# Residual rows of the output tiles by transposing DMAs and two additions instead of identity matmuls

### What does this kernel compute?

```python
W = weights[condition]
y = jnp.einsum('bct,bcd->bdt', x, W)
...
h = jnp.einsum('bsd,nrd->nbsr', y, lora_A)
coef = (SCALE * lora_weights)[:, None, None]
lora_out = jnp.einsum('nbsr,nor->bso', h, lora_B * coef)
base = jnp.einsum('bsd,od->bso', y, W) + bias
x = x + (base + lora_out)
```

### What does the change do?

X3 is laid out tile by tile, so that the 8 blocks (2 halves by 4 channel blocks) of 128x128 of one tile stand side by side. For each tile a transposing DMA on SyncE's queue turns them (128 x 1024 fp16, 256 KB) into `rows3`, four buffers that lie in the memory of the weights Wc. VectorE adds the high and the low rows into the tile's output buffer (fp32), Pool adds the bias row there, and VectorE's last operation adds the scaled PSUM bank. The eight identity matmuls of each tile and the fp16 identity go.

```diff
-        X3 = sb("X3", [128, NP, KD, NB4, 4 * T], fp16)
-        id16 = sb("id16", [128, 128], fp16)
+        X3 = sb("X3", [128, NB4, NP, KD, 4 * T], fp16)
...
+        rows3 = Wc[:, :, :, :].rearrange("p s k n -> p (s k n)").rearrange("p (i m n) -> p i m n", i=4, m=NP * KD)
...
+            def turn_result(t):
+                if t >= 4:
+                    sp.wait_ge(sem["rows_summed"], t - 3)
+                sp.dma_start_transpose(rows3[:, t % 4], X3[:, t].rearrange("p s k n -> p (s k n)")).then_inc(sem["x3_turned"][t % 4], 16)
+
+            sp.wait_ge(sem["x3_lo"], NCH * KD)
+            for t in range(4):
+                turn_result(t)
             for t in range(NB4):
+                if t + 4 < NB4:
+                    turn_result(t + 4)
                 sp.wait_ge(sem["o_ready"], t + 1)
                 sp.dma_start(out[4 * t:4 * t + 4].rearrange("b d n -> d b n"), osb[:, t % 4, :]
                              ).then_inc(sem["stored"][t % 4], 16)
...
+            pl.wait_ge(ld["bias"], 16)
+            for t in range(NB4):
+                pl.wait_ge(sem["rows_summed"], t + 1)
+                G.tensor_tensor(osb[:, t % 4, :], osb[:, t % 4, :], bb3[:, :], ALU.add).then_inc(sem["rows_biased"], 1)
...
-            v.wait_ge(ld["bias"], 16)
-
...
-            lo(0)
+            def row_sum(t):
+                v.wait_ge(sem["x3_turned"][t % 4], 16 * (t // 4 + 1))
+                if t >= 4:
+                    v.wait_ge(sem["stored"][t % 4], 16 * (t // 4))
+                part = rows3[:, t % 4].rearrange("p (s k) n -> p s (k n)", s=NP)
+                TT(osb[:, t % 4, :], part[:, 0], part[:, 1], A).then_inc(sem["rows_summed"], 1)
+
+            lo(0), row_sum(0)
             for t in range(NB4):
                 if t + 1 < NB4:
-                    lo(t + 1)
+                    lo(t + 1), row_sum(t + 1)
                 v.wait_ge(sem["m_ready"], t + 1)
-                if t >= 4:
-                    v.wait_ge(sem["stored"][t % 4], 16 * (t // 4))
-                STT(osb[:, t % 4, :], ZB[t % 2][:, :], 1.0 / SBD, bb3[:, :], Mu, A).then_inc(sem["o_ready"], 1)
+                v.wait_ge(sem["rows_biased"], t + 1)
+                STT(osb[:, t % 4, :], ZB[t % 2][:, :], 1.0 / SBD, osb[:, t % 4, :], Mu, A).then_inc(sem["o_ready"], 1)
...
-                mm3(ZB[t % 2][:, :], lambda a: BD[:, a, t, :], lambda b: phl[:, t % 2, b, :], True, False)
-                for k in range(KD):
-                    for s in range(NP):
-                        last = mm(ZB[t % 2][:, 128 * k:128 * k + 128], X3[:, s, k, t, :], id16[:, :], False,
-                                  k == KD - 1 and s == NP - 1)
-                last.then_inc(sem["m_ready"], 1)
+                mm3(ZB[t % 2][:, :], lambda a: BD[:, a, t, :], lambda b: phl[:, t % 2, b, :], True, True
+                    ).then_inc(sem["m_ready"], 1)
```

More of the change, by code:

```diff
@@ L139, in build @@
         asn = Wf[:, :, :, :].rearrange("p s k n -> p (s k n)").bitcast(fp32)
-        stage = [X3[:, i // 2, 0:KD].rearrange("p k t n -> p (k t n)").bitcast(fp32)[
+        stage = [X3[:, 8 * (i // 2):8 * (i // 2) + 8].rearrange("p t s k n -> p (t s k n)").bitcast(fp32)[
             :, 2048 * (i % 2):2048 * (i % 2) + 2048].rearrange("p (k n) -> p k n", k=KD) for i in range(4)]
@@ L226, in build @@
             "ex_ready h2_ready hw_ready hw_turned hw_hi hw_lo r_ready x3_sum x3_hi x3_lo "
-            "bd_ready p_ready p_hi p_lo m_ready o_ready").split()}
+            "bd_ready p_ready p_hi p_lo m_ready o_ready rows_summed rows_biased").split()}
         sem["x_loaded"] = [semaphore(f"x_loaded{k}") for k in range(KD)]
@@ L232, in build @@
         sem["toep"] = [semaphore(f"toep{i}") for i in range(2)]
+        sem["x3_turned"] = [semaphore(f"x3_turned{i}") for i in range(4)]
         sem["stored"] = [semaphore(f"stored{i}") for i in range(4)]
@@ L243, in x3 @@
         def x3(s, o, c):
-            return X3[:, s, o, :, bass.ds(c * (HC * 4), HC * 4)].rearrange("p t (h b) -> p t h b", b=4)
+            return X3[:, :, s, o, bass.ds(c * (HC * 4), HC * 4)].rearrange("p t (h b) -> p t h b", b=4)
         def bc(ap, shape, axis):
@@ L781, in _ @@
             clipped_weight(0)
-            step(TS(id16[:, :], ident, SBD, None, Mu))
             step(V.tensor_copy(idb[:, :], ident))
@@ L1501, in project @@
                         pe.wait_ge(sem["x3_lo"], (NCH - 1) * KD + (k + 1))
-                    last = mm3(YB[t % 2][:, :], lambda a: X3[:, a, k, t, :], lambda b: W3[:, b, k, :],
+                    last = mm3(YB[t % 2][:, :], lambda a: X3[:, t, a, k, :], lambda b: W3[:, b, k, :],
                                k == 0, k == KD - 1)
```

### What does the profiler show before the change?

The page is one execution under the profiler, slowest core; times in us unless marked ns, Lnnn a source line. Parts: engine busy times, 40 slices in busy tenths (PEclk is TensorE's granted clock), DMA queues, the critical chain, the costliest instruction groups (busy, mean ns, idle before and its releaser), DMA issues.

```text
span 470.3 us, 8312 instructions
## 1 busy us (share of the span) xinstructions
PE 422.3 (90%) x3304; PEld 229.4 (49%) x3304; DVE 326.7 (69%) x738; ACT 185.2 (39%) x297; POOL 64.9 (14%) x76
## 2 busy tenths in 40 slices
PE   0469968789888999999999999999998999999996
PEld 0436423544464553547455445546553555355553
DVE  7895497687998638699767869976778643533332
ACT  3667337463427653024661302456312143311111
POOL 0000158001111300020220002036700000000000
PEclk9997959899999999999999999999999999999999
DMA  7976804362200001230000220001030000012112
GB/s 239 422 237 211 257 18 139 99 220 91 89 3 1 1 1 67 97 106 3 2 0 1 90 89 0 0 0 52 13 115 0 1 1 1 0 56 80 69 68 89
DMA packets 18863, 35.62 MB, mean 76 GB/s; under 512 B 2800, under 2 KB 4880, under 8 KB 18192
## 3 DMA queue, kind: packets, MB, share of 16 engines
q1 hardware_dynamic: 17680, 32.84, 20.1%
q0 software_dynamic: 1152, 2.36, 1.7%
HBM read 30.92 MB, written 4.28 MB: 75 GB/s over the span
## 4 chain that ended last, share of the span: by engine, by line
PE 56%; DVE 30%; ACT 7%; issue 6%; DMA 0%; DVEq 0%
PE out L1145 25%; PE row L1145 9%; PE out L1138 5%; PE row L1253 4%; PE misc L1145 4%; PE row L1138 4%; DVE small L804 2%; DVE mid L856 2%; DVE row_tiles L812 2%; DVE row_tiles L811 2%; DVE row_tiles L797 2%; DVE mid L857 2%; DVE mid L967 2%; DVE mid L920 2%; PE turned L1138 1%
## 5 line engine op out<-in xcount | busy, mean ns | idle before, releaser
L467 ACT ACTIVATE row_tiles<-row_tiles,cst,small 128x512 f32<-128x512 f32 x32 | 25.9, 809 | 53.6 <-DVE small L806 53.6
L1145 PE MATMUL out<-mid,M 128*128 128x512 f16 x192 | 44.3, 380 | 2.7 <-DVE mid L876 2.3
L1145 PE MATMUL row<-row_tiles,X 128*128 128x512 f16 x192 | 44.4, 379 | 1.1 <-DVE X L972 1.1
L1145 PE MATMUL out<-mid,Wc 128*128 128x512 f16 x192 | 43.3, 379 | 2.3 <-DVE mid L920 2.3
L1145 PE MATMUL out<-mid,Wf 128*128 128x512 f16 x192 | 43.7, 379 | 0.0
L1145 PE MATMUL out<-Wqk,mid 128*128 128x512 f16 x192 | 43.1, 379 | 0.2 <-DVE mid L940 0.2
L1253 PE MATMUL row<-toeplitz,x_in_chunk 128*64 128x512 f32 (+3 forms) x256 | 36.8, 440 | 0.0
L1122 DVE SCALAR_TENSOR_TENSOR toeplitz<-row,toeplitz 128x512 f16<-128x512 f32 x16 | 11.1, 692 | 37.0 <-ACT toeplitz L634 37.0
L339 POOL TENSOR_TENSOR small<-small,cst 128x1 f32<-128x1 f32 x16 | 7.2, 452 | 195.4 <-DVE small L801 195.4
L347 POOL TENSOR_TENSOR row_tiles<-row_tiles,b_row 128x512 f32<-128x512 f32 x16 | 21.0, 1318 | 73.0 <-DVE row_tiles L846 72.9
L1145 PEld LDWEIGHTS out<-mid,M 128*128 128x128 f16 x192 | 17.8, 98 | 26.9 <-DVE mid L876 5.7
(11 more groups left out here) (258 smaller groups left out, 787.2 us busy)
## 6 DMA issues: line engine op xcount, KB each, us to landing
toeplitz<-s_kernels SPq DMA_DIRECT2D x16, 512.0 KB, 3.6
x_in_chunk<-xT SPq DMA_DIRECT2D x16, 256.0 KB, 3.5
out<-mid SPq DMA_DIRECT2D x16, 256.0 KB, 2.4
X<-w SPq DMA_DIRECT2D x2, 1024.0 KB, 9.6
mid<-masks_p SPq DMA_DIRECT2D x2, 1024.0 KB, 13.0
mid<-masks_n SPq DMA_DIRECT2D x2, 1024.0 KB, 15.0
Wf<-AsN SPq DMA_DIRECT2D x1, 1024.0 KB, 7.6
X<-Wc SPq DMA_DIRECT2D x1, 1024.0 KB, 8.0
```

The source lines that it names most:

```text
L467: A(YM[:, j, :], YM[:, j, :], Id, bias=magic, scale=scale[:, j:j + 1]).then_inc(done, 1)
L1145: last = P.matmul(o, lhsT(a), rhs(b), start=start and n == 0, stop=stop and n == NP)
```

### How fast was the old version?

| | before |
|---|---|
| time, median of 3 runs | 472.31 us (470.35 to 472.56) |
| time of the profiled execution | 472.12 us |
| its span in the trace | 470.3 us |
| TensorE matmul, busy | 422.3 us (90%) |
| VectorE, busy | 326.7 us (69%) |
| ScalarE, busy | 185.2 us (39%) |
| Pool, busy | 64.9 us (14%) |
| DMA queue q1 (all but gathers), share of 16 engines | 20.1% |
| granted TensorE clock, mean | 0.978 of full |

### What was predicted before the run?

TensorE was taken to bound the final stage; removing 0.45 us in each of 16 tiles gives 472.3 - 7.2 = 465.1 us with everything added hidden. Predicted 465.5 us, range 463.5 to 482 us; faster 0.62, same 0.06, slower 0.32.

### Faster or slower?

Change in run time: -0.84%.

| | before | after |
|---|---|---|
| time, median of 6 runs each | 471.33 us (469.75 to 472.98) | 467.45 us (465.55 to 468.13) |
| time of the profiled execution | 472.12 us | 465.55 us |
| its span in the trace | 470.3 us | 463.7 us |
| first projection of the last stage to the end of the span | 62.05 us | 56.53 us |

The ratio is 0.9916, 95% interval 0.9891 to 0.9941: 3.9 us faster, between 2.8 and 5.1 us. The stage of the output tiles alone became 5.52 us shorter (470.3 - 408.25 against 463.7 - 407.17).

A forecast was written before the change was run, and what follows sets the result against it.

The forecast's parts named there:

- its sum of 465.1 us: Whole kernel: 472.3 - 7.2 = 465.1 us, if the transposes and additions are all hidden.
- It is on the chain in every tile.: Final stage: the eight identity matmuls, 0.45 us, are on the chain in each of 16 tiles; removal gains 7.2 us.
- Neither is waited for by TensorE closely: Final stage: VectorE's and Pool's added 128x512 additions don't hold TensorE closely; a bank is needed again only two tiles later.
- hidden if one takes under 3.24 us: Final stage: transposes of 256 KB, four buffers, have some 9 us to land and 3.24 us each in throughput.
- a rival with 4.8 us and 490 us: Final stage: each transpose occupies its queue 4.8 us, 77 us from 408 us on; ends near 490 us; slower had 0.32.
- A third VectorE operation of about 0.69 us: Final stage: VectorE's added 128x512 addition per tile makes about 2.1 us of a tile's 3.24 us.
- Pool's 1.32 us: Final stage: Pool's added 128x512 addition per tile takes 1.32 us; Pool is otherwise idle there.

### Why was the prediction right in direction and too large?

**The main cause.** TensorE sets the pace of the last stage, and eight identity matmuls of 0.45 us stood on its chain in each output tile. They are gone, and a tile takes 3.24 us in place of 3.69. It is shown from both sides. With the identity matmuls left out of the kernel before, and nothing in their place, the stage took 55.4 us against 62.05 us. With them put back into the changed kernel, beside all transposes and additions, it took 62.8 us against 56.5 us, and the time returned to that of before (ratio 1.0005, 0.9980 to 1.0029).

**Time and range.** Forecast were 465.5 us and a range of 463.5 to 482 us; the time was 467.45 us. The gain was given as 7.2 us, and the measured one is 3.9 us (2.8 to 5.1). The miss in time, 2.0 us, is smaller than that of the gain, 3.3 us, in part by luck: the forecast started from 472.3 us, the median of three runs, where six gave 471.33, and 0.4 us stand between its sum of 465.1 us and its 465.5 without a reason. The sign is shown, since the interval of the ratio lies under 1. But the gain is only 0.8%, and the forecast one was 1.4%: if a change within 2% counts as the same, the prediction's 0.06 for the same was much too low and its 0.62 for faster too high. These terms of the sum were off:

- *"It is on the chain in every tile."* It was in 15 of 16. The identity matmuls of tile 14 ran while ScalarE and VectorE split the last projection, 1.4 us in which TensorE had only them and tile 14's three block-diagonal matmuls to do. Off by 0.45 us.
- *"Neither is waited for by TensorE closely."* True of TensorE and of every tile but the last. There is no next tile there, and what counts is the end of the store. The last sum of turned rows on VectorE came behind the last low-half correction, Pool's 1.26 us behind the sum, and VectorE's final addition began 1.16 us after TensorE's end, where it had begun after 0.02 us. With the row sums one tile earlier on VectorE it began at once, and the stage took 55.55 us in place of 56.53. The sum had no term for the tail, and it was the largest miss: 1.1 us.
- *What stands ahead of the stage was taken as unchanged.* The loop over the chunks was 0.5 us longer: VectorE had an idle stretch of 0.38 us at one place of it. It went in a run in which the operation that makes the fp16 identity was kept in the opening (distances of 79.89 us between the writes of X3, as before, in place of 80.26 and 80.02). What makes it stays open. No row of before could have told this.

From these, 6.7 - 1.1 = 5.6 us are won in the stage (5.52 measured) and 0.5 us lost ahead of it: 5.0 us.

**The rest is the draw of the clock.** The runs of either kernel fall into two groups, by TensorE's mean granted clock. In the traces the difference lies in the opening: from 60 to 90 us the clock was 0.77 on the mean (a mix of its two levels, 2.4 and 1.2 GHz) in the kernel before and 0.89 in the changed one. The kernel before with only the new layout had 0.89 too, and the changed one with the identity matmuls put back 0.77, so either value comes with either kind of kernel. Over 23 runs of the kernel before those with a mean clock of 0.98 or more had a median of 470.40 us (13) and the others 472.58 us (10). Of 21 runs of kernels with the transposes 11 were in the first group, so nothing shows that the change moves the odds. Of the changed kernel itself two runs of six were in it (465.55 and 466.21 us), four in the second (median 467.52 us). Like against like the change gains 4.5 and 5.1 us against those 23 runs, and 4.2 and 5.0 us against the six beside it, which is near the 5.0 us above. Of these six three lie at 469.75 to 470.35 us and three at 472.31 to 472.98, so that their median falls between the groups, while that of the changed kernel falls in its upper group: so 3.9 us. With the row sums one tile earlier three of four runs were in the first group, and the median, 464.72 us, came out 1.6 us under its forecast.

**The transposes.** The forecast let them be hidden if one takes under 3.24 us, and gave a rival with 4.8 us and 490 us. They are hidden: VectorE waited for one once, 1.1 us at the first tile, off the path. For the rival a transpose had to take up its queue for 4.8 us; SyncE's queue was taken up for 1.36 us by the issue of one (median; 2.9 us at most) and 0.56 us by a store, 1.9 us of a tile's 3.24. The margin of the DMA engines was narrower. At the start of the stage, with five transposes issued one behind the other, they were full (99% from 415 to 425 us); after that they were 70% busy where they were 18%. That is 2.3 us in each tile of 3.24, and about 1.0 us of the tile was free. Over the stage a transpose comes to an estimated 1.7 us of the 16 engines and a store of the same size to 0.7 us. The transposes moved in much smaller packets: 16 of them added 16,896 packets and 4.19 MB, that is 1,056 packets of 248 bytes each, where a store has 144 packets; that this makes them slower isn't shown. The Trainium skill, page "Advanced Engine Details and Errata", section "X-Bar Transpose (TRN2)", says that transposing DMAs are as fast as regular ones; this trace disagrees, since by these estimates 256 KB in 1.7 us is some 150 GB/s and in 0.7 us some 370 GB/s. The measurement decides. That the transposes were hidden was a bet that came out, as the prediction had no row of one.

**The engines.** A third VectorE operation of about 0.69 us was forecast, and it took 0.68 us at the median (0.72 on the mean); Pool's 1.32 us came as 1.27. VectorE's older operations kept their length (691 against 692 ns and 684 against 681 ns), though Pool now worked in the stage. The new layout of X3, put alone into the kernel before, costs nothing that can be seen (ratio 1.0003, 0.9980 to 1.0026).

### What carries over to other kernels?

Work that only moves data through the busiest engine is worth its steps on the chain of waits, times the tiles in which it is on that chain; look at the last two tiles by themselves, since there its removal may gain nothing, and helpers that are free in the steady state lengthen the end. Issue such helpers a tile earlier than they need be. Ahead of moving work to the DMA engines, compare their busy time for each tile with the tile's period, not only the time to landing. Look at the first tiles apart from the steady ones, since transfers issued at once at the start can fill the engines. Compare runs at like granted clock where the effect is near one per cent.

### What did the runs show of the hardware that was not expected?

- A transposing DMA from SBUF to SBUF of 128 x 1024 fp16 (256 KB) keeps the 16 engines busy for an estimated 1.7 us, 2.4 times as long as a plain store to HBM of the same size (0.7 us), yet it lands in 3.3 us against 2.6 us. The share of the engines rose from 0.18 to 0.70 over the stage.
- Taking one instruction of VectorE out of the opening put an idle stretch of 0.38 us, without a releaser, into the loop over the chunks; putting it back, with its buffer, took it away (the chunk distances 80.26 and 80.02 us against 79.89 and 79.89 us). Of seven kernels the two without it have the stretch.
- Over 23 runs of the kernel before on one chip the times fell into two groups some 2 us apart, 470.4 us and 472.6 us at the median, with a mean granted clock of 0.98 and more in one and less in the other.
